# Interleaving the first layer norm with the first quarter of the K projection

### What is the reference?

```python
x = L0_attn_x                                     # (4, 4096, 2048) f32
n = _layernorm(x)
q, k, v = n @ Wq, n @ Wk, n @ Wv                  # 16 heads of 128
scores = einsum('bthd,bshd->bhts', q, k) * tril   # masked scores become 0, not -inf
out = einsum('bhts,bshd->bthd', softmax(scores / T**0.5), v) @ Wo
x = x + _layernorm(out)
n = _layernorm(x)
g = (n @ gate_w.T) * gate_s
u = (n @ up_w.T) * up_s
f = ((silu(g) * u) @ down_w.T) * down_s
x = x + _layernorm(f)
```

### What was edited?

The first K quarter's matmuls are recorded inside the LN1 loop: after every two chunks come the four tiles (64 matmuls) that use these 512 tokens. `wres0` moves to memory that LN1 doesn't use (that of `a_all`, written only in attention), and its first load is issued ahead of LN1; `wres1` takes the place of `xc0`. The second quarter's load waits for the chunks that used `xc0`, not for all of LN1. In K and Q the loop over token blocks is now outside that over output columns.

```diff
@@ -180,7 +180,8 @@
     c.ao_all = A("ao_all", [128, ND * 512], F32, offset=o_big + 65536)
     c.xc_own = A("xc_own", [128, ND * 512], F32, offset=o_big + 98304)
     c.out_all = A("out_all", [128, ND * 512], F32, offset=o_big + 98304)
-    c.wres = [A(f"wres{i}", [128, ND * 512], BF16, offset=o_w + i * 16384) for i in range(2)]
+    c.wres = [A("wres0", [128, ND * 512], BF16, offset=o_aall),
+              A("wres1", [128, ND * 512], BF16, offset=o_w)]
     c.xc = [A(f"xc{i}", [128, ND * CHA], F32, offset=o_w + i * 16384) for i in range(2)]
     c.y_all = A("y_all", [128, ND * 512], F32, offset=o_w)
     c.wob = [A(f"wob{i}", [128, 1024], BF16, offset=o_r6 + i * 2048) for i in range(2)]
@@ -327,7 +328,10 @@
     ev_ln_bc_user = None
     ev_rows_prev = None
     sq_user = (None, None)
-    for ch in range(NCHA):
+    ln1_state = {"sq_user": sq_user}
+
+    def emit_ln1_chunk(ch):
+        nonlocal ev_ln_bc_user, ev_rows_prev
         b = ch % 2
         t0 = ch * CHA
         w = []
@@ -336,14 +340,14 @@
         ev_x = dma(c, "sync", f"qx{b}", c.xc[b][:].rearrange("p (j t) -> p j t", j=ND),
                    xT3[:, :, t0:t0 + CHA], waits=w)
         tiles = [c.xc[b][:, j * CHA:(j + 1) * CHA] for j in range(ND)]
-        ev_mbc, ev_rbc, ev_rows1, sq_user = ln_stats(
+        ev_mbc, ev_rbc, ev_rows1, ln1_state["sq_user"] = ln_stats(
             c, tiles, CHA, sum_bank=4, sq_bank=5, mbc_bank=2, rbc_bank=3,
             tile_waits=[[ev_x]] * ND,
             war_banks=W(ev_rows_prev) if ch >= 1 else [],
             war_bc=W(ev_ln_bc_user) + ([ev_ones] if ch == 0 else []),
-            sq_user_prev=sq_user)
+            sq_user_prev=ln1_state["sq_user"])
         ev_rows_prev = ev_rows1
-        ev_chunk_rd[b] = [r.mark("pe"), r.mark("act")]
+        ev_chunk_rd[b] = [r.mark("pe"), r.mark("act"), r.mark("pool")]
         last = None
         for j in range(ND):
             p_ = j % 2
@@ -357,7 +361,6 @@
             last = ev_t1[p_]
         ev_apply[ch] = last
         ev_ln_bc_user = last
-    ev_ln1_done = [ev_apply[-1], r.mark("pe"), r.mark("act")]
 
     ev_evac = [None, None]
     ev_kstage = [None, None]
@@ -370,7 +373,7 @@
         tile_ct += 1
         ev = None
         for i in range(ND):
-            w = ([wload] + W(ev_evac[bank])) if i == 0 else []
+            w = (list(wload) + W(ev_evac[bank])) if i == 0 else []
             ev = mm(c, c.pb[bank][:], lhs_fn(i), rhs_fn(i),
                     start=(i == 0), stop=(i == ND - 1), waits=w,
                     inc=(i == ND - 1))
@@ -381,43 +384,57 @@
                               d[scr].ap()[r0:r0 + 128, c0:c0 + 512],
                               c.kstage[bank][:], waits=[eva])
 
-    qctr = 0
+    wkq = d["wk"].ap().rearrange("(i p) o -> p i o", p=128)
+    ev_wl_q0 = dma(c, "gpsimd", "qw0",
+                   c.wres[0][:].rearrange("p (i o) -> p i o", i=ND),
+                   wkq[:, :, 0:512])
+    for cc in range(8):
+        emit_ln1_chunk(2 * cc)
+        emit_ln1_chunk(2 * cc + 1)
+        for o in range(4):
+            proj_tile("kscr", o * 128, cc * 512,
+                      lambda i, o=o: c.wres[0][:, i * 512 + o * 128:i * 512 + o * 128 + 128],
+                      lambda i, cc=cc: c.xln[:, i * T + cc * 512:i * T + cc * 512 + 512],
+                      [ev_wl_q0, ev_apply[2 * cc + 1]])
+    ev_wres_user[0] = r.mark("pe")
+
+    qctr = 1
     cast_before = {"V": ("gwT", "gwc", "qb1"), "Q": ("uwT", "uwc", "qcw0")}
     for wname, producer in (("wk", "K"), ("wv", "V"), ("wq", "Q")):
         if producer in cast_before:
             sn, dn, sem_ = cast_before[producer]
             ev_cast[sn] = dma(c, "gpsimd", sem_, d[dn].ap(), d[sn].ap())
         for qu in range(4):
+            if producer == "K" and qu == 0:
+                continue
             wb = qctr % 2
             wl = W(ev_wres_user[wb])
-            if qctr == 0:
-                wl += list(ev_ln1_done)
-            elif qctr == 1:
-                wl += list(ev_ln1_done)
+            if qctr == 1:
+                wl += W(ev_apply[NCHA - 2]) + list(ev_chunk_rd[0] or [])
             srcw = d[wname].ap().rearrange("(i p) o -> p i o", p=128)
             ev_wl = dma(c, "gpsimd", f"qw{wb}",
                         c.wres[wb][:].rearrange("p (i o) -> p i o", i=ND),
                         srcw[:, :, qu * 512:(qu + 1) * 512], waits=wl)
             if producer == "K":
-                for o in range(4):
-                    for cc in range(8):
+                for cc in range(8):
+                    for o in range(4):
                         proj_tile("kscr", (qu * 4 + o) * 128, cc * 512,
                                   lambda i, o=o: c.wres[wb][:, i * 512 + o * 128:i * 512 + o * 128 + 128],
                                   lambda i, cc=cc: c.xln[:, i * T + cc * 512:i * T + cc * 512 + 512],
-                                  ev_wl)
+                                  [ev_wl])
             elif producer == "V":
                 for u in range(NS):
                     proj_tile("vscr", u * 128, qu * 512,
                               lambda i, u=u: c.xln[:, i * T + u * 128:i * T + u * 128 + 128],
                               lambda i: c.wres[wb][:, i * 512:(i + 1) * 512],
-                              ev_wl)
+                              [ev_wl])
             else:
-                for o in range(4):
-                    for cc in range(4):
+                for cc in range(4):
+                    for o in range(4):
                         proj_tile("qscr", (qu * 4 + o) * 128, cc * 512,
                                   lambda i, o=o: c.wres[wb][:, i * 512 + o * 128:i * 512 + o * 128 + 128],
                                   lambda i, cc=cc: c.xln[:, i * T + cc * 512:i * T + cc * 512 + 512],
-                                  ev_wl)
+                                  [ev_wl])
             ev_wres_user[wb] = r.mark("pe")
             qctr += 1
```

### What did one profiled run look like?

One profiled execution on the slowest core, in us unless ns is written; L12 is line 12 of the kernel. 1 busy time (PEld: TensorE's weight loads), 2 busy tenths in 40 slices (PEclk: granted clock), 3 DMA queues, 4 the chain that ended last, 5 costly groups with the idle time before them and its releaser, 6 DMA issues.

```text
span 7239.6 us, 58128 instructions; the slowest of 8 cores (7213.8 to 7239.6 us)
## 1 busy us (share of the span) xinstructions
PE 5207.2 (72%) x20384; PEld 1880.1 (26%) x20384; DVE 1354.0 (19%) x2028; ACT 1131.9 (16%) x1953; POOL 714.6 (10%) x1048
## 2 busy tenths in 40 slices
PE   2669189549545769874877985788698758876985
PEld 0124034214222214321222431122143212222431
DVE  2630000000004430003423001232300022213001
ACT  0001011001002200002420000453000035520000
POOL 3630000000000030011003002000300010003002
PEclk9999599779777879996887998888799979897998
DMA  6332932662866414325432433432144242322432
GB/s 94 104 70 57 117 63 62 88 86 62 105 82 170 122 57 144 118 87 144 98 96 68 147 111 93 121 76 81 56 140 123 93 119 64 73 79 68 140 116 87
DMA packets 724677, 702.22 MB, mean 97 GB/s; under 512 B 287856, under 2 KB 664688, under 8 KB 713840
## 3 DMA queue, kind: packets, MB, share of 16 engines
q1 hardware_dynamic: 536944, 427.92, 21.2%
q0 software_dynamic: 27200, 102.76, 12.1%
q10 hardware_dynamic: 160256, 167.82, 7.3%
HBM read 742.45 MB, written 136.31 MB: 121 GB/s over the span
## 4 chain that ended last, share of the span: by engine, by line
PE 53%; DMA 18%; DVE 9%; another core or an unknown queue 8%; POOL 5%; issue 4%; SPq 2%; ACT 1%; DVEq 0%; ACTq 0%; POOLq 0%
PE pb L225 53%; DMA dbig<-dwc 6%; DVE rows_a L231 3%; DMA wob<-woc 3%; DMA ubig<-uwc 2%; DMA gbig<-gwc 2%; DVE t L231 2%; SPq L219 2%; POOL xbf L243 2%; POOL sq L243 1%; POOL y_all L243 1%; DMA xc<-xT 1%; DMA qscr<-kstage 1%; DVE ao_all L231 1%
## 5 line engine op out<-in xcount | busy, mean ns | idle before, releaser
L225 PE MATMUL pb<-xln,wres 128*128 128x512 bf16 x3072 | 690.3, 389 | 391.0 <-ACT kstage L237 358.0
L225 PE MATMUL pb<-h_all,dbig 128*128 128x512 bf16 x2816 | 675.4, 386 | 229.8 <-DMA dbig<-dwc 200.0
L231 DVE SCALAR_TENSOR_TENSOR sm<-pb,mask 128x512 f32<-128x512 f32 x512 | 346.3, 690 | 2599.5 <-PE pb L225 2596.6
L225 PE MATMUL pb<-z_all,gbig 128*128 128x512 bf16 x2816 | 639.6, 382 | 56.2 <-DMA gbig<-gwc 34.8
L225 PE MATMUL pb<-z_all,ubig 128*128 128x512 bf16 x2816 | 625.4, 379 | 34.9 <-DMA ubig<-uwc 34.6
L225 PE MATMUL pb<-qh,kh 128*128 128x512 bf16 x1280 | 532.9, 441 | 82.8 <-DMA qh<-qscr 77.0
L225 PE MATMUL pb<-wres,xln 128*128 128x512 bf16 x2048 | 452.7, 385 | 185.4 <-ACT kstage L237 185.4
L243 POOL CAST xbf<-ao_all 128x512 bf16<-128x512 f32 x128 | 78.2, 611 | 4799.5 <-DVE ao_all L231 4134.2
L225 PEld LDWEIGHTS pb<-xln,wres 128*128 128x128 bf16 x3072 | 305.4, 100 | 776.0 <-issue 431.2
L225 PE MATMUL pb<-pt,vh 128*128 128x512 bf16 x1280 | 501.3, 392 | 0.0
L225 PE MATMUL pb<-pt,ones_bf 128*1 128x512 bf16 x1280 | 489.0, 382 | 0.0
(11 more groups left out here) (56 smaller groups left out, 2804.4 us busy)
## 6 DMA issues: line engine op xcount, KB each, us to landing
gbig<-gwc SPq DMA_DIRECT2D x176, 512.0 KB, 4.7
ubig<-uwc SPq DMA_DIRECT2D x176, 512.0 KB, 4.9
dbig<-dwc ACTq DMA_DIRECT2D x352, 256.0 KB, 2.7
kh<-kscr SPq DMA_DIRECT2D x64, 1024.0 KB, 5.8
vh<-vscr SPq DMA_DIRECT2D x256, 256.0 KB, 6.8
xc<-xT SPq DMA_DIRECT2D x16, 2048.0 KB, 10.9
mask<-maskT SPq DMA_DIRECT2D x4, 8192.0 KB, 40.6
wob<-woc ACTq DMA_DIRECT2D x128, 256.0 KB, 2.7
```

What stands on the lines that cost most here:

```text
L225: return E.matmul(o, l, rr, start=st, stop=sp)
L231: return getattr(E, n)(*a, **k)
```

### How fast was the old version?

| | before |
|---|---|
| median of 2 runs | 7414.65 us (7407.18 to 7422.13) |
| profiled execution, its own time | 7241.19 us |
| span of the profile | 7239.6 us |
| TensorE (PE) busy | 5207.2 us (72%) |
| VectorE (DVE) busy | 1354.0 us (19%) |
| GpSimd (POOL) busy | 714.6 us (10%) |
| chain that ended last, PE's share | 53% |
| PE in stretch 200 to 300 us (LN1) | 61.72 us busy, clock 1.00 |
| PE in stretch 600 to 650 us (K projection) | 50.00 us busy, clock 1.00 |
| PE in stretch 800 to 1000 us (K projection, cast running) | 87.59 us busy, clock 0.71 |

### Did it help?

The edit cost 0.78% of the run time.

The change makes the kernel slower by 0.8%: its time is 1.0078 times that of the kernel before, 95% interval 1.0056 to 1.0101. The median of 12 executions is 7552.65 us (7288.53 to 7609.81), that of 10 of the kernel before 7435.42 us (7229.13 to 7516.49).

What follows compares the result with a forecast made beforehand. The prediction took LN1 to be bound by the cycle of its two buffers. Eight pairs cost about 145 us more and 109 + 18 are saved, +15 to +20 us in sum; forecast no change, 7432 us, between 7390 and 7480.

Steps and rivals of the forecast that it cites:

- each burst waits for the apply just ahead of it: In LN1, TensorE's in-order bursts wait for the second chunk's apply and hold up the next sums; eight pairs cost about 145 us.
- no change, +15 to +20 us, between 7390 and 7480: Whole kernel: 7432 us; chance 0.95 of within 2%, 0.02 of faster and 0.03 of slower by over 2%.
- the start of LN1: First load of x ahead of LN1: no cost in the sum; a collision with the early cast only on the slow side.
- the slow case: Bursts at the low clock lose some 100 us more; with a first load colliding with the early cast, near 7565 us.
- 63 to 64 us: Two chunks of LN1 with one burst: statistics, rows and apply to 51, then the burst less 2 us; against 44 to 46.
- the 13.7: One burst of 64 matmuls on TensorE after each pair in LN1: 13.7 us, eight times.
- 109 us: Time after LN1: 512 matmuls taken out, at 234 in 50 us, save 109 us.
- The 17 us that I expected: Whole kernel: about 145 us more for eight pairs against 109 + 18 saved, a sum of +15 to +20 us.
- the cycle of its two buffers: LN1: load, statistics, apply, load again sets the pace, 44 us from one load to the next for two chunks.
- the exposed weight load of 18.4 us: Weight load that TensorE waits for after LN1: the change removes its 18.4 us.
- the casts behind would only shift: Casts behind the first K quarter: they move in time only, with no term in the sum.

### Why was the prediction wrong?

**The main cause, which I had named but sized too small: each burst waits for the apply just ahead of it, so that apply and burst both lie in series with the statistics.** TensorE executes its instructions in the recorded order. Each burst of 64 K matmuls waits for the apply of the pair just read, and the sums of the next chunk stand behind the burst. GpSimd has two small buffers to run ahead with and then stops too: in LN1 it waited 177.3 us for TensorE, where it had waited 7.3. A pair of chunks went from 44.3 to 66.6 us. With the same bursts recorded one pair later, so that what they wait for is long done, a pair took 53.0 us and the kernel 0.9932 of the time before, with an interval of 0.9889 to 0.9975. With the bursts taken out of LN1 and all else of the change kept, a pair took 43.3 us and one execution 7185.12 us, beside 7212.73 and 7214.09 of the kernel before. The Trainium skill (TensorE: Matmul & The Clock Gate, "Step-by-step: what each phase is for") says that matmuls stay in program order and only weight loads are pulled ahead; the trace agrees: the first sums of a new chunk, whose input GpSimd had begun to prepare at 292.65 us, ran behind the burst of 298.68 us, at 315.21.

**Wait and burst cost more together than each alone.** The wait with one matmul instead of 64 gave pairs of 51.3 us, the burst without the wait 53.0, neither 43.3, both 66.6. Each alone costs 8 to 10 us, together they cost 23. The chains of waits show why. Two chunks' statistics with their rows stand in every pair, some 36 us (12.5 + 6 + 12.5 + 4.6). The burst's 17 us on top make 53, the wait's 14 make 50 to 51, and both make 67. With neither, a pair took not 36 us but 43.3, since the cycle of load, statistics and apply through the two buffers then set its length. So the first 7 us of either are hidden, once. This is added up from the chains, not tested by a run of its own.

**The forecast "no change, +15 to +20 us, between 7390 and 7480" was wrong: measured are +0.8%, 53 us at the end of K's second quarter, and a median of 7552.65 us.** The steps that failed are the sizes of two terms of the sum, the start of LN1, which was put at nothing, and the length of a pair; a third went the other way. They account for the 53 us. The medians lie 117 us apart, and what makes up the rest of that stays open.

- *The start of LN1 was taken as unmoved.* I had put a weight load that collides with the cast ahead of it only into the slow case. The first cast began at 112.7 us instead of 96.5. With the weights loaded after chunk 0's statistics it began at 96.4, and K's second quarter ended 15.8 us earlier. This term is 16 us.
- *A pair was put at 63 to 64 us and took 66.6*, which is 8 times 3, some 24 us. Most of that is the burst, 15.6 to 16.6 us instead of the 13.7 that I had taken from back-to-back matmuls: after 13.6 us of waiting the clock stood at its level of 1.2 GHz, and the first 13 matmuls followed each other at 427 ns instead of 213. The Trainium skill (the same page, "What's actually happening") gives 1.2 GHz for an idle and 2.4 GHz for a busy TensorE; the two spacings agree, one being twice the other. With the wait filled by 40 unused matmuls the burst took 14.0 us and a pair 65.0, so filling it gave back 1.7 of the 3 us. The slow case, in which whole bursts run at half rate, did not come in the profile, where the clock rose within each burst; that the median lies near the 7565 us given for that case doesn't bear it out.
- *The quarter taken out of the time after LN1 was worth a little more than 109 us.* Before, two quarters took 230.2 us, 115 each. This went the other way by 6 us.

The 17 us that I expected, + 16 + 24 - 6, give 51 of the 53 measured.

**What was right:** that LN1 was bound by the cycle of its two buffers and not by an engine, that the bursts would be paid in series, that the exposed weight load of 18.4 us would go, and that the casts behind would only shift. The loss of 53 us at the second quarter arrived at attention as 52.

**What I didn't see:** the changed loop order lets K begin before LN1 ends. With the bursts taken out of LN1, TensorE started K at 449.8 us, 33 us before the kernel before did, though LN1 had begun 10 us later. Of the 33 us, 14 are the start under LN1's last apply and 19 the wait for the weights that is gone.

### What carries over to other kernels?

Before work is put into an engine's idle time, ask what it waits for and what stands behind it in that engine's order: a filler whose input was made just before turns overlapped steps into a chain, and the same filler one iteration later may not. Two delays can cost more together than the sum of what each costs alone, so price them together. And sum such a change over the whole cycle with the start and the clock in it, since terms of 16 and 24 us made most of the loss here.

### What did the runs show that I had not expected?

In these traces the column of the granted clock reads too high ahead of a core's first dense matmuls. In the kernel before it is 1.00 for all of LN1 and on to the first K tile:

```profile
482.40:488.00 5.60, 5.53 (x16) 2.12 (x17) 0.00 (x0) 0.00 (x0) 0.00 (x0) 1.00 1.17 170
```

But the weight loads of that tile, in the timeline of the same kernel, follow each other at 427 ns, as at the lower level:

```profile
483.27 0.15 PEld L225 LDWEIGHTS pb<-xln,wres 128*128 128x128 bf16 x1 [0.28 <-issue]
483.70 0.15 PEld L225 LDWEIGHTS pb<-xln,wres 128*128 128x128 bf16 x1 [0.28 <-issue]
484.13 0.15 PEld L225 LDWEIGHTS pb<-xln,wres 128*128 128x128 bf16 x1 [0.28 <-issue]
```

The sums inside LN1 show it too, where inputs were ready and they ran back to back. Timeline of TensorE, first in LN1 of the kernel before, then right behind a burst of the kernel after:

```profile
362.59 0.42 PE L225 MATMUL pb<-sq,ones_bf 128*1 128x256 bf16 x1
362.81 0.42 PE L225 MATMUL pb<-xbf,ones_bf 128*1 128x256 bf16 x1
```

```profile
315.32 0.27 PE L226 MATMUL pb<-sq,ones_bf 128*1 128x256 bf16 x1
315.43 0.27 PE L226 MATMUL pb<-xbf,ones_bf 128*1 128x256 bf16 x1
```

The column reads 1.00 at both places, yet these matmuls of 256 columns start 0.22 us apart in the first and 0.11 in the second. In the kernel after, ahead of its first burst, they also start 0.21 to 0.22 us apart, with the column at 1.00.

So the mean clock, 0.869 before and 0.847 after on the slowest cores, is no sign that the change lowered the clock: by this spacing LN1 ran at the lower level in both, and the column shows it only once the first burst has come. The runs without bursts in LN1 read 0.867 to 0.871, those with the bursts 0.845 to 0.855, in line with that. What a stretch's clock was is read more safely from the spacing of its matmuls.
